# Graph network on one core: layer norm of the node features moved to ScalarE in the count stage, and the order of three transfers changed

**Trace summary.** One profiled execution on the slowest core, in us unless ns is written; L12 is line 12 of the kernel. 1 busy time (PEld: TensorE's weight loads), 2 busy tenths in 40 slices (PEclk: granted clock), 3 DMA queues, 4 the chain that ended last, 5 costly groups with the idle time before them and its releaser, 6 DMA issues.

```text
span 1795.2 us, 24710 instructions
## 1 busy us (share of the span) xinstructions
PE 1352.4 (75%) x6711; PEld 846.5 (47%) x6711; DVE 1294.3 (72%) x3751; ACT 730.6 (41%) x1254; POOL 795.8 (44%) x639
## 2 busy tenths in 40 slices
PE   3666667289898956699999999999505578877592
PEld 3333333245554546467776677767404332222351
DVE  8899999532323165879988999898445999996515
ACT  0477777234343420123333333333100579888100
POOL 5132232000000006888888888888530378887000
PEclk9888888689999975699999999999555589899696
DMA  0011111333232003244444444444320000000001
GB/s 22 29 45 44 48 44 35 116 113 110 71 106 70 23 13 82 65 109 123 119 118 118 121 124 120 118 119 124 110 75 5 0 1 1 0 1 1 3 1 27
DMA packets 94347, 115.45 MB, mean 64 GB/s; under 512 B 44685, under 2 KB 86470, under 8 KB 94271
## 3 DMA queue, kind: packets, MB, share of 16 engines
q1 hardware_dynamic: 60926, 84.38, 14.7%
q0 software_dynamic: 33344, 30.15, 7.7%
HBM read 63.71 MB, written 50.29 MB: 64 GB/s over the span
## 4 chain that ended last, share of the span: by engine, by line
DVE 43%; PE 24%; DMA 13%; issue 10%; POOL 5%; ACT 3%; DVEq 1%; SPq 1%; ACTq 0%; POOLq 0%
PE PS L1206 11%; DMA running_sums<-arena 7%; DVE arena L618 6%; DVE PS L1020 4%; DVE arena L619 4%; DVE X L619 4%; DMA arena<-src_part,counts_T 4%; DVE arena L1041 4%; POOL arena L512 3%; DVE arena L905 3%; DVE arena L881 2%; PE PS L1182 2%; PE PS L1244 2%; DVE arena L891 2%; POOL arena L523 2%
## 5 line engine op out<-in xcount | busy, mean ns | idle before, releaser
L512 POOL DMA_INDIRECT arena<-src_part,counts_T x345 | 437.9, 1269 | 105.2 <-issue 73.5
L533 POOL TENSOR_TENSOR arena<-arena 125x500 f32<-125x500 f32 (+1 forms) x175 | 196.2, 1152 | 134.1 <-ACT arena L1574 133.2
L1206 PE MATMUL PS<-counts_T,arena 125*96 125x500 f16 (+1 forms) x1050 | 213.8, 360 | 7.8 <-DVE arena L711 7.8
L1420 PE MATMUL PS<-arena 125*97 125x500 f32 (+1 forms) x350 | 179.0, 617 | 41.3 <-DVE arena L1041 34.8
L495 POOL DMA_INDIRECT dst_part_at_first_edge<-arena,row_of x25 | 34.7, 1387 | 391.5 <-DVEq L838 384.2
L1206 PEld LDWEIGHTS PS<-counts_T,arena 125*96 125x96 f16 x1050 | 118.8, 125 | 105.3 <-issue 32.4
L1549 ACT ACTIVATE arena<-arena 125x480 f32<-125x480 f32 x85 | 51.3, 604 | 266.7 <-DVE arena L929 266.7
L1360 PE MATMUL PS<-arena,counts_T 125*96 125x500 f16 x380 | 150.0, 395 | 12.1 <-DVE arena L881 12.1
L618 DVE TENSOR_SCALAR arena<-arena 125x125 bf16<-125x125 int16 x588 | 156.6, 266 | 2.1 <-PE PS L1139 1.5
L486 POOL DMA_INDIRECT arena<-dst_runs,row_of x50 | 71.9, 1439 | 186.1 <-ACT arena L1483 168.4
L743 DVE TENSOR_TENSOR arena<-PS,arena 125x384 f32<-125x384 f32 (+1 forms) x21 | 10.8, 515 | 192.1 <-PE PS L1217 192.1
(11 more groups left out here) (300 smaller groups left out, 2771.0 us busy)
## 6 DMA issues: line engine op xcount, KB each, us to landing
dst_part_at_first_edge<-zeros SPq DMA_DIRECT2D x120, 166.0 KB
arena<-dst_part_at_first_edge SPq DMA_DIRECT2D x85, 234.4 KB
running_sums<-arena SPq DMA_DIRECT2D x85, 234.4 KB
arena<-src_part,counts_T POOLq DMA_INDIRECT x345, 4.3
counts_T<-src_last_steps SPq DMA_DIRECT2D x21, 244.1 KB
lent_counts<-counts_T SPq DMA_DIRECT2D x1, 4577.6 KB
counts_T<-lent_counts SPq DMA_DIRECT2D x1, 4577.6 KB
arena<-edge_attr_T SPq DMA_DIRECT2D x104, 7.8 KB
```

The costliest lines, as they stand in the source:

```text
L512: pool.indirect_dma_start(out=Z[:, slot, k, :], out_offset=None, in_=P_dram, in_offset=bass.IndirectOffsetOnAxis(ap=src_idx[:, i * G + k:i ...
L533: pool.tensor_tensor(v, v, dst_rows[:, k % 2, 0, 0:nn], ALU.add).then_inc(att_added, 1)
L1206: last = pe.matmul(PS[0:D, 512 * (k % 2):512 * (k % 2) + nn], SPL[:, s, b, :] if isinstance(b, int) else SPL[:, s, bass.ds(b, 1), :].rearr ...
L1420: pe.matmul(PSO[k % 2][:, 0:nn], HS[:, i, :], att[:, j % SLOTS, 0:nn], start=i == 0, stop=i == B - 1).then_inc(att_psum, 1)
```

**Starting point.**

| | before |
|---|---|
| time, median of 3 runs | 1804.15 us (1803.9 to 1805.33) |
| profiled execution | 1797.0 us, span 1795.2 us |
| VectorE busy | 1294.3 us (72%) |
| TensorE busy (matmul) | 1352.4 us (75%) |
| ScalarE busy | 730.6 us (41%) |
| GpSimd busy | 795.8 us (44%) |

**Computes.**

```python
def _layernorm(x, axis=-1, eps=1e-05):
    m = jnp.mean(x, axis=axis, keepdims=True)
    v = jnp.var(x, axis=axis, keepdims=True)
    return (x - m) / jnp.sqrt(v + eps)
...
h = jnp.maximum(_layernorm(x, axis=-1), 0.0)
x = x + _L0_gnn_ref(h, edge_index, W_in, b_in, gcn_W, gcn_b, W_out, b_out)
# _L0_gnn_ref: h = relu(h @ W_in.T + b_in); three times
#   h = h + relu(gcn_conv(h)), a product with W and a sum over edges
#   scaled by rsqrt(degree) on both sides; then h @ W_out.T + b_out
h = jnp.maximum(_layernorm(x, axis=-1), 0.0)
# layer 1 needs the mean and variance of relu(edge_attr @ W_edge + b_edge)
# over all edges (the "statistics")
```

**Modification.** The features are loaded in the setup. In the count stage ScalarE computes, in windows that have no row to count, the negated mean and the sum of squared deviations of one block each (50 activations with an accumulated sum), then one square root, then 25 activations that subtract the mean and apply the ReLU in place. GpSimd turns the sums into variances. VectorE multiplies X by the reciprocal deviations after its last one-hots, and TensorE transposes X itself. X is loaded a second time during the convolutions, since the layer needs the raw features again. The ring of one-hots has 15 slots and no longer uses X. GpSimd writes the row of ones. On SyncE's queue the loads for the first two groups of statistics come before the lent counts, which go out in six pieces between the groups; the stores of zeros begin two groups later.

```diff
-HOTS = 16
+HOTS = 15
...
+LENT_AT = {1: (0, 1, 2), 4: (3,), 6: (4,), 8: (5,)}
...
-        onehotR = [half[:, r * (B * W // 2):(r + 1) * (B * W // 2)].bitcast(fp16) for half in (hotsR, X_words) for r in range(HOTS // 2)]
+        onehotR = [words[:, r * (B * W // 2):(r + 1) * (B * W // 2)].bitcast(fp16)
+                   for words, n in ((hotsR, 8), (below_words, HOTS - 8)) for r in range(n)]
...
@ SyncE
             sp.wait_ge(runs_below_sum, 1)
+            sp.dma_start(X[:, :, :], x.rearrange("(b p) c -> p b c", p=P)).then_inc(ld_x, 16)
...
-            sp.wait_ge(step_counts, 1 + S - HOTS // 2)
-            sp.dma_start(X[:, :, :], x.rearrange("(b p) c -> p b c", p=P)).then_inc(ld_x, 16)
             sp.wait_ge(zeros_set, 1)
             sp.wait_ge(attr_ones, 1)
-            sp.wait_ge(ct_done, 1)
-            sp.dma_start(CT_dram, CT_lent).then_inc(ct_stored, 16)
             for i, (e0, tiles, n) in enumerate(STAT_GROUPS):
...
+                if i in LENT_AT:
+                    if i == 1:
+                        sp.wait_ge(ct_done, 1)
+                    for b in LENT_AT[i]:
+                        sp.dma_start(CT_dram[:, b, :], CT_lent[:, b, :]).then_inc(ct_stored, 16)
+                if i == 3:
+                    sp.wait_ge(hT_psum, NG)
+                    sp.dma_start(X[:, :, :], x.rearrange("(b p) c -> p b c", p=P)).then_inc(ld_x, 16)
-                if i < ZERO_GROUPS:
+                if 0 <= i - 2 < ZERO_GROUPS:
...
@ GpSimd
+                    if n == 27:
+                        pool.wait_ge(x_squares, B)
+                        pool.tensor_scalar(lnv[:, :], lnv[:, :], 1.0 / D, LN_EPS, ALU.mult, ALU.add).then_inc(x_var, 1)
+            pool.wait_ge(window_out, NWIN)
+            pool.wait_ge(var_ready, 1)
+            pool.memset(TB[D:D + 1, :], 1.0).then_inc(tb_ones, 1)
@ VectorE, after the one-hots
+            dve.wait_ge(x_std, 1)
+            link(dve.reciprocal(lnv[:, :], lnv[:, :]))
+            dve.wait_ge(x_centred, B)
+            for g in range(NG):
+                bl = slice(G * g, G * g + G)
+                dve.tensor_tensor(X[:, bl, :], X[:, bl, :], lnv[:, bl].unsqueeze(2).to_broadcast([P, G, D]), ALU.mult).then_inc(x_normed, 1)
             dve.wait_ge(runs_counted, 2 * B)
...
+            dve.tensor_scalar(dinv[:, :], deg[:, :], 1.0, None, ALU.add).then_inc(var_ready, 1)
             dve.wait_ge(window_out, NWIN)
             dve.memset(attr, 1.0).then_inc(attr_ones, 1)
...
-            dve.tensor_scalar(dinv[:, :], deg[:, :], 1.0, None, ALU.add).then_inc(var_ready, 1)
             rsqrt(dinv[:, :])
-            dve.wait_ge(ld_x, 16)
-            layer_norm()
...
                 if l == 1:
+                    dve.wait_ge(ld_x, 32)
@ TensorE
-            transposes(grouped=True)
+            transposes(rows_in=X)
+            pe.wait_ge(tb_ones, 1)
             products(0, D + 1)
@ ScalarE
+            def moment_of_x(b, second):
+                if not second:
+                    act.activation(bn_rows[:, 0, :], X[:, b, :], ACT.Copy, scale=-1.0 / D, accum_out=lnm[:, b:b + 1]).then_inc(x_mean, 1)
+                else:
+                    act.wait_ge(x_mean, b + 1)
+                    act.activation(bn_rows[:, 1, :], X[:, b, :], ACT.Square, bias=lnm[:, b:b + 1], accum_out=lnv[:, b:b + 1]
+                                   ).then_inc(x_squares, 1)
+            def centred_x(b):
+                act.wait_ge(x_squares, b + 1)
+                act.activation(X[:, b, :], X[:, b, :], ACT.Relu, bias=lnm[:, b:b + 1]).then_inc(x_centred, 1)
...
                 if w % 3 == 2 and w // 3 < 2 * B:
                     count_row(w // 3)
+                elif w < 3 * B:
+                    if w == 0:
+                        act.wait_ge(ld_x, 16)
+                    moment_of_x(w // 3, w % 3)
+                elif w == 87:
+                    act.wait_ge(x_var, 1)
+                    act.activation(lnv[:, :], lnv[:, :], ACT.Sqrt).then_inc(x_std, 1)
+                elif w >= 99 and 2 * (w // 3 - 33) + w % 3 < B:
+                    centred_x(2 * (w // 3 - 33) + w % 3)
             root(dinv[:, :])
-            root(lnv[:, :])
-            ones_row()
```

More of the change, by code:

```diff
@@ L138, in build_program @@
         keyR = take(P, S)
-        hotsR = take(P, HOTS // 2 * B * W // 2)
+        hotsR = take(P, 8 * B * W // 2)
         slot_table = take(1, S // U * REGS).bitcast(i32).rearrange("p (g r) -> p g r", r=REGS)
@@ L154, in build_program @@
         onehotL = hotsL.bitcast(bf16).rearrange("p (r k) -> p r k", r=HOTS)[:, :, 0:P]
-        X_words = X[:, :, :].rearrange("p b c -> p (b c)")
-        onehotR = [half[:, r * (B * W // 2):(r + 1) * (B * W // 2)].bitcast(fp16) for half in (hotsR, X_words) for r in range(HOTS // 2)]
+        onehotR = [words[:, r * (B * W // 2):(r + 1) * (B * W // 2)].bitcast(fp16)
+                   for words, n in ((hotsR, 8), (below_words, HOTS - 8)) for r in range(n)]
         def hot(s):
-            return (s - (S - HOTS // 2)) % HOTS
+            return s % HOTS
         iota_n = X[:, :, :].rearrange("p b c -> p (b c)").bitcast(i16)[:, 0:3126]
@@ L322, in build_program @@
         pool_consts = sem("pool_consts")
+        x_mean, x_squares, x_var, x_std, x_centred, x_normed = (
+            sem("x_mean"), sem("x_squares"), sem("x_var"), sem("x_std"), sem("x_centred"), sem("x_normed"))
         dve_chain = sem("dve_chain")
@@ L373, in _ @@
                     sp.dma_start(attr[32 * t:32 * t + DE, i % 2, 0:n], edge_attr_T[:, e0 + t * n:e0 + t * n + n]).then_inc(ld_attr[i % 2], 16)
-                if i < ZERO_GROUPS:
+                if i in LENT_AT:
[7 more added lines that the diff above has]
+                if 0 <= i - 2 < ZERO_GROUPS:
                     for t in range(5):
-                        reach(sp, d_zero[t], 16 * i)
-                        w0 = (5 * i + t) * ZW
+                        reach(sp, d_zero[t], 16 * (i - 2))
+                        w0 = (5 * (i - 2) + t) * ZW
                         sp.dma_start(F_dram.rearrange("(p j) c -> p (j c)", p=P)[:, w0:w0 + ZW], zeros[:, :]).then_inc(d_zero[t], 16)
@@ L817, in copy_to @@
                 return use
-            dve.wait_ge(ct_stored, 16)
+            dve.wait_ge(ct_stored, 16 * (B - LENT))
             dve.memset(ea, 1.0).then_inc(ea_ones, 1)
@@ L1158, in _, with transposes @@
             n_h = [0]
-            def transposes(grouped=False):
+            def transposes(grouped=False, rows_in=H):
                 pe.wait_ge(prod_used, n_prod[0]) if n_prod[0] else None
                 for g in range(NG):
-                    if g == 0 or grouped:
+                    if rows_in is X:
+                        pe.wait_ge(x_normed, g + 1)
+                    elif g == 0 or grouped:
                         n_h[0] += 1
@@ L1169, in transposes @@
                     for k in range(G):
-                        last = pe.transpose(PT[n_t[0] % 2][0:D, k, 0:P], H[:, g * G + k, :], ident[:, :])
+                        last = pe.transpose(PT[n_t[0] % 2][0:D, k, 0:P], rows_in[:, g * G + k, :], ident[:, :])
                     last.then_inc(hT_psum, 1)
```

**Effect.** New time over old: 0.9894, so faster.

The kernel with the change took 1782.02 us (median of 6 runs, 1777.85 to 1790.73), the kernel before 1803.02 us (6 runs, 1798.39 to 1805.33). The ratio on record is 0.9894, 95% interval 0.9872 to 0.9915: about 19 us faster. The two medians alone differ by 21.0 us. The forecast was 1778.3 us, range 1773 to 1786.

The account below looks back on a forecast made before the run. Between the last count matmul and the first transposed features a serial chain, not an engine's throughput, was taken as the bound. 1804.15 - 26.8 (earlier transposes) + 1.0 (ScalarE's activations, queued loads) = 1778.3 us, range 1773 to 1786.

Parts of the forecast that it names:

- Where the gain comes from: Between last count matmul and first transposes: transposes start at about 316.5 instead of 343.3 us, 26.8 us earlier.
- ScalarE has room: Count stage: ScalarE, idle 69.5 us, takes 75 small activations of 0.2 to 0.45 us each; 0.5 us charged.
- strongest rival: Count stage: all 75 activations delay windows, 34 us, and VectorE waits for slots; 1811 us; slower given 0.02.
- Transfers queued behind the features' second load: Statistics' loads, wanted 27 us earlier: first lies ready; 0.5 us charged for loads queued behind the features' second load.
- the forecast's own sum: Whole kernel: 1804.15 - 26.8 + 1.0 = 1778.3 us, the 1.0 being two charges of 0.5 us.

**Why the prediction was right on the gain and short on its price.**

**Where the gain comes from: right.** The forecast was that the transposes of the layer norm would start right behind the last window of counts, 26.8 us earlier than before. Before, TensorE idled 27.6 us there, behind a wait of 8.9 us for the features, four VectorE passes of 2.65 us each and a row of ones of 2.8 us. In the changed kernel the transposes started at 318.56 instead of 343.50 us, 24.9 us earlier and not 26.8, since the last window itself came 2.2 us later. They ran at a granted clock of 1.00 instead of 0.51, and so the first product started at 323.21 instead of 349.76: 26.55 us. With the layer norm put back on VectorE alone the transposes started at 332.19, so 13.6 of the 24.9 us come from ScalarE's norm, and 11.3 from the early load and GpSimd's row of ones.

**ScalarE has room: right.** The forecast charged 0.5 us for 75 more activations in the count stage. They took 0.28 to 0.37 us each, 50 of them with 0.2 us more for reading the accumulator; ScalarE's idle time before the window copies fell from 69.5 to 47.2 us. The forecast's strongest rival, in which VectorE waits for slots in return and the time is 1811 us, did not come: VectorE waited 0.7 us for slots, against 0.6 before. TensorE did wait for ScalarE, 12.0 us for cleared banks against 0.8, but VectorE, which sets the pace there, was not held up by it. The last window came 2.2 us later, but with the same activations and only the features' second load moved forward it came at 315.27 us, before the 315.93 of the kernel without them; so this slip is not put down to the activations. The Trainium skill, "TensorE: Matmul & The Clock Gate", Part 1, says that the clock gate follows how busy TensorE has been. By that rule TensorE's pace in this sparse stage can differ. The trace of the changed kernel agrees with the rule in the first convolution, with a granted clock of 1.00 where TensorE was busy throughout (355 to 375 us) and 0.50 right behind its wait of 5.22 us. In the count stage the traces show only that the pace differs, with 0.78 and 0.94 in the stage's last 28 us of two kernels with the same instructions there.

**Transfers queued behind the features' second load: the step that failed.** The forecast charged 0.5 us for it. The first convolution took 12.6 us longer (104.3 against 91.7). Of these 8.2 us were waits of TensorE for edge attributes, and 4.4 us the lower clock behind them: 32 matmuls took 8.69 us after the wait of 5.22 us, 6.96 before the change. The forecast asked only whether the first groups of attributes would lie ready. They did: the first four groups were served without a wait. It did not ask what the rest of the queue would meet once the convolutions began 26.6 us earlier: a second load of 1,172 KB, three lent blocks of 763 KB each and 830 KB of zeros for each group of statistics, on transfer engines that moved 101 to 118 GB/s in the 20 us windows from 355 to 435 us. From about 343 to 349 us they had been nearly idle, with nothing issued. SyncE was held up as well: it issued the sixth group's attributes only at 385.9 us, after 10.86 us spent on issuing five stores of zeros. Moving only the second load into that gap left one wait of 2.2 us and a first convolution of 94.1 us; moving the three blocks to the second convolution as well brought it to 91.8 us, with no wait and a granted clock of 1.00 from 355 to 415 us. So the whole 12.6 us is the backlog.

The Trainium skill, "DMA: Bandwidth & Descriptors", section "Queues, rings and completion order", says that on each DMA engine descriptors are consumed in ring order. By that rule a small load waits for what was issued before it; the trace agrees, since loads of 7.8 KB each, issued by 388.3 us behind a lent block and five stores of zeros, let TensorE go on only at 395.80.

**The main cause of the measured outcome** is that the layer norm, the features' load ahead of it and the row of ones left the path between the count stage and the first product (26.55 us), less 12.6 us that a backlog of transfers took back in the first convolution. Both halves of the change are needed for it: with the queue back in its old order, the lent counts in front, TensorE waited 14.2 us at the first group of statistics and 8.7 us at a later one, the first convolution took 119.4 us, and the time was 1.0011 of the kernel before. With the norm back on VectorE it was 1.0011 as well.

**What stays open.** At the mark behind the second layer's products the changed kernel was 13.2 us ahead, at its end 17.0. The stretch between holds no changed instruction, and it took 1102.5 us before, 1098.7 in the changed kernel, and 1105.6, 1102.4, 1105.8 and 1099.0 in the four edited ones. So some 7 us of difference between single profiled executions come from there. Of the 3.8 us between the kernel before and the changed one, 3.3 lie in the stretch's first 590 us; the cause was not tried.

**What was luck.** The forecast gain was 25.8 us, the measured one 19 us by the ratio and 21.0 by the medians, and the traces account for 13.2 us of it in the stages that the change touches. With the backlog at its measured 12.6 us instead of 0.5, the forecast's own sum would have been about 1790 us, above its range. That 1782.02 us fell inside the range is therefore partly luck.

**What to carry to other kernels.**

When a serial stretch is taken out, every stream that used to run under it loses that time. List what the queue must deliver by the new, earlier deadlines, with bytes and the measured rate, not only the first item. Place bulk transfers with no early deadline where the queue's timeline shows a gap: here one changed condition was worth about 8 us by the ratios and 10.2 us of the first convolution in the traces.

Moving elementwise work to an engine that idles between paced steps cost little here even though its instructions were small. Six banks stood between it and TensorE; whether fewer would have done was not tried.

**What was not expected of the hardware.**

- A wait of 5.22 us in the middle of dense matmuls cost more than itself: the eight matmuls behind it took 1.99 us instead of 1.09, and the next 32 took 8.69 instead of 6.96. TensorE's granted clock was 0.50 from 395.8 to 400 us and 1.00 again from 402 us; of its two levels, 1.2 and 2.4 GHz, that is the lower and then the higher one. A wait of 2.46 us was followed by 1.36 and 8.33 us for the same two groups, but one of 2.25 us, in the kernel with the second load moved forward, by 1.09 and 6.96.
- SyncE's own issue slowed when transfers were in arrears. Five stores of zeros needed 3.23 us to issue at the start of the convolutions and 14.03 us behind the second load, 11.86 of them for a single store. Four loads of 7.8 KB needed 22.56 us behind the store of 4,578 KB.
- GpSimd wrote a row of 3,125 ones in one partition in 2.70 us; ScalarE had needed 2.80.
